# A graph attention layer: row gathers of 127 rows, and one more gather for the 128th

### Which function is being tuned?

```python
h = jnp.maximum(_layernorm(x), 0.0)                  # x: 12500 x 128
h = (h @ W_node.T).reshape(12500, 4, 32)
e = (edge_attr_64 @ W_edge.T).reshape(400000, 4, 32)
att = jnp.sum(jnp.concatenate([h[src], h[dst], e], -1) * a, -1)
att = jnp.where(att > 0, att, 0.2 * att)
m = jnp.maximum(segment_max(att, dst), 0.0)
ex = jnp.exp(att - m[dst])
denom = segment_sum(ex, dst) + (400000 - deg)[:, None] * jnp.exp(-m)
w = ex / denom[dst]
return x + segment_sum(w[:, :, None] * h[src], dst).reshape(12500, 128)
```

### What does the change do?

Each row gather covers runs 0 to 126. For run 127, SP loads the chunk's 25 source indices into 25 partitions, one more gather on GpSimd brings these 25 rows into a buffer of their own, and SP moves them into partition 127 of the row buffer. VectorE also waits for that move.

```diff
--- before.py
+++ after.py
@@ -27,6 +27,7 @@
 CHUNK = 25
 SLOTS = CHUNK + 1
 CUT = 16
+FULL = 127
 GROUP = 7
 OUT_GROUP = 7
 EPS = 1e-5
@@ -156,6 +157,8 @@
         seed_c = sb("seed_c", [P, 2, CHUNK, H])
         feat_c = sb("feat_c", [P, 2, PAIRS, P])
         rows = sb("rows", [P, 2, CHUNK, W])
+        left_i = sb("left_i", [CHUNK, 2], I32)
+        left = sb("left", [CHUNK, 2, W])
         keep = sb("keep", [P, H, SLOTS])
         seed_s = sb("seed_s", [P, H, SLOTS])
         tgt_s = sb("tgt_s", [P, H, SLOTS])
@@ -230,6 +233,7 @@
             sem("edge_step"), sem("tail_diag"), sem("tail_spread"), sem("same_ready"), sem("tail_ready"), sem("tail_end_in"), sem("tail_step"))
         run_seed_in, staged, seed_out, seeds_ready = sem("run_seed_in"), sem("staged"), pair("seed_out"), sem("seeds_ready")
         src_in, dstc_in, seed_in, feat_in, rows_in, end_in = pair("src_in"), pair("dstc_in"), pair("seed_in"), pair("feat_in"), pair("rows_in"), sem("end_in")
+        left_ids_in, left_in, left_out = pair("left_ids_in"), pair("left_in"), pair("left_out")
         carries, scores_ready, kept, seeded, tgt_filled, added, scored, leaked, floored, topped = (
             sem("carries"), sem("scores_ready"), sem("kept"), sem("seeded"), sem("tgt_filled"), sem("added"), sem("scored"), sem("leaked"),
             sem("floored"), sem("topped"))
@@ -315,6 +319,7 @@
             def load_ids(t, b):
                 sp.dma_start(src_c[:, b, :], src[:, bass.ds(t * CHUNK, CHUNK)]).then_inc(src_in[b], 16)
                 sp.dma_start(dst_c[:, b, :], dst_runs[:, bass.ds(t * CHUNK, SLOTS)]).then_inc(dstc_in[b], 16)
+                sp.dma_start(left_i[:, b:b + 1], src[FULL:P, bass.ds(t * CHUNK, CHUNK)].rearrange("o c -> c o")).then_inc(left_ids_in[b], 16)
 
             def load_feats(t, b):
                 sp.dma_start(feat_c[:, b, :, :].rearrange("p i e -> p (i e)"), feats[bass.ds(t * P, P), :]).then_inc(feat_in[b], 16)
@@ -364,7 +369,18 @@
                     load_feats(t, b)
                 sp.dma_start(seed_c[:, b, :, :], seeds_v[:, bass.ds(t * (CHUNK * H), CHUNK * H)].rearrange("p (c h) -> p c h", h=H)).then_inc(seed_in[b], 16)
 
-            pairwise(sp, T, load_chunk, store_running, lag=2)
+            def place_left(t, b, before):
+                sp.wait_ge(left_in[b], 16 * (before + 1))
+                sp.dma_start(rows[FULL:P, b, :, :], left[:, b, :]).then_inc(left_out[b], 16)
+
+            def load_and_place(t, b, before):
+                load_chunk(t, b, before)
+                if not (isinstance(t, int) and t == 0):
+                    place_left(t - 1, 1 - b, before if b else before - 1)
+                if isinstance(t, int) and t == T - 1:
+                    place_left(t, b, before)
+
+            pairwise(sp, T, load_and_place, store_running, lag=2, after=2)
             store_running(T, T % 2, T // 2)
 
 
@@ -435,10 +451,15 @@
                 pool.wait_ge(src_in[b], 16 * (before + 1))
                 pool.sem_inc(pool_past, 1)
                 last = isinstance(t, int) and t == T - 1
+                pool.wait_ge(left_ids_in[b], 16 * (before + 1))
+                pool.sem_inc(pool_past, 1)
+                at_least(pool, left_out[b], 16 * before)
+                pool.sem_inc(pool_past, 1)
+                gather(left[:, b, :], table, left_i[:, b:b + 1]).then_inc(left_in[b], 16)
                 for c in range(CUT if last else CHUNK):
-                    gather(rows[:, b, c, :], table, src_c[:, b, c:c + 1]).then_inc(rows_in[b], 16)
+                    gather(rows[0:FULL, b, c, :], table, src_c[0:FULL, b, c:c + 1]).then_inc(rows_in[b], 16)
                 for c in range(CUT if last else CHUNK, CHUNK):
-                    gather(rows[:, b, c, :], table, src_c[:, b, c:c + 1]).then_inc(end_in, 16)
+                    gather(rows[0:FULL, b, c, :], table, src_c[0:FULL, b, c:c + 1]).then_inc(end_in, 16)
 
             def gather_and_seed(t, b, before):
                 gather_chunk(t, b, before)
@@ -812,6 +833,7 @@
                     dve.wait_ge(rows_in[src_b], 16 * (CHUNK * came + CUT))
                 else:
                     dve.wait_ge(rows_in[src_b], 16 * CHUNK * (came + 1))
+                dve.wait_ge(left_out[src_b], 16 * (came + 1))
                 rows_h = rows[:, src_b, lo:hi, :].rearrange("p c (h w) -> p h w c", h=H)
                 dve.tensor_tensor(att_t, att_t, rows_h[:, :, HD, :], ALU.add).then_inc(scored, 1)
                 dve.wait_ge(scored, t + 1)
```

### What does the profiler show before the change?

How to read it: one execution, slowest core, us unless ns; L and a number is a source line. 1 busy time by engine, 2 the same in 40 slices (tenths; PEclk the granted TensorE clock), 3 DMA queues, 4 the chain that set the end, 5 groups by cost and what they waited for, 6 DMA issues and landing times.

```text
span 4347.5 us, 19395 instructions
## 1 busy us (share of the span) xinstructions
PE 781.7 (18%) x3576; PEld 763.9 (18%) x3576; DVE 2324.4 (53%) x2930; ACT 1298.1 (30%) x927; POOL 3257.6 (75%) x3435
## 2 busy tenths in 40 slices
PE   4101212121212121111112121212121211111110
PEld 4101212121212121111112121212121211111110
DVE  7115555555646465555555555556464655555553
ACT  3203333232323232323232333323232323232320
POOL 6777777777777777777777777777777777777757
PEclk8555555555555555555555555555555555555555
DMA  6414444444444444444444444444444444444444
GB/s 190 142 24 128 152 128 151 129 146 134 142 138 138 142 133 148 128 152 128 152 128 152 127 152 128 147 133 143 137 140 141 135 145 128 152 127 152 128 140 141
DMA packets 224224, 597.83 MB, mean 138 GB/s; under 512 B 118529, under 2 KB 131329, under 8 KB 207569
## 3 DMA queue, kind: packets, MB, share of 16 engines
q1 hardware_dynamic: 113104, 366.56, 23.2%
q0 software_dynamic: 111104, 231.13, 20.4%
HBM read 359.85 MB, written 237.57 MB: 137 GB/s over the span
## 4 chain that ended last, share of the span: by engine, by line
POOL 52%; issue 22%; DMA 11%; ACT 8%; DVE 5%; PE 1%; SPq 1%; POOLq 0%; ACTq 0%; DVEq 0%
POOL rows L388 48%; DMA src_c<-in_src 7%; ACT dump L596 7%; DMA rows<-table,src_c 3%; POOL seeds L391 2%; POOL dump L388 1%; PE banks L482 1%; DMA dump<-running,last_idx 1%; DVE xn L715 1%; SPq L357 0%; PE banks L475 0%; DVE top L771 0%; DVE att L816 0%; ACT expd L580 0%; DVE expd L836 0%
## 5 line engine op out<-in xcount | busy, mean ns | idle before, releaser
L388 POOL DMA_INDIRECT rows<-table,src_c x3125 | 2960.7, 947 | 955.9 <-issue 935.1
L518 PE MATMUL banks<-wscore,feat_c 128*128 128x8 f32 x3250 | 714.5, 362 | 3314.8 <-DVE banks L842 3292.5
L518 PEld LDWEIGHTS banks<-wscore,feat_c 128*128 128x128 f32 x3250 | 702.7, 331 | 3326.8 <-DVE banks L842 3133.8
L771 DVE TENSOR_TENSOR_SCAN sums<-fade_w,banks 128x3432 f32<-128x3432 f32 (+1 forms) x126 | 913.4, 7249 | 4.3
L816 DVE TENSOR_TENSOR att<-att,rows 128x100 f32<-128x100 f32 (+1 forms) x126 | 43.7, 347 | 1601.3 <-DMA rows<-table,src_c 1601.2
L580 ACT ACTIVATE expd<-expo 128x100 f32<-128x100 f32 (+1 forms) x126 | 36.0, 286 | 2606.7 <-DVE expo L831 2606.7
L596 ACT ACTIVATE dump<-sums 128x3300 f32<-128x3300 f32 (+1 forms) x126 | 773.9, 6142 | 0.3 <-DVE sums L771 0.3
L842 DVE TENSOR_TENSOR banks<-rows,banks 128x3300 f32<-128x3300 f32 (+1 forms) x126 | 765.2, 6073 | 0.0
L588 ACT ACTIVATE fade_w<-fade 128x3432 f32<-128x3432 f32 (+1 forms) x126 | 383.4, 3043 | 83.4 <-DVE fade L838 83.4
L388 POOL DMA_INDIRECT dump<-running,last_idx x98 | 100.6, 1027 | 31.7 <-issue 27.4
L391 POOL DMA_INDIRECT seeds<-seed_val,seed_idx x98 | 95.2, 971 | 29.9 <-issue 29.9
(11 more groups left out here) (140 smaller groups left out, 740.8 us busy)
## 6 DMA issues: line engine op xcount, KB each, us to landing
running<-dump SPq DMA_DIRECT2D x124, 1700.0 KB, 6.5
feat_c<-in_feats SPq DMA_DIRECT2D x125, 832.0 KB, 7.9
rows<-table,src_c POOLq DMA_INDIRECT x3125, 2.5
rows<-in_x SPq DMA_DIRECT2D x21, 448.0 KB, 3.9
table<-tab SPq DMA_DIRECT2D x14, 462.0 KB, 4.9
out<-fade_w SPq DMA_DIRECT2D x14, 448.0 KB, 4.6
seeds<-blank SPq DMA_DIRECT2D x5, 1250.0 KB, 12.7
seed_c<-seeds SPq DMA_DIRECT2D x125, 50.0 KB, 7.6
```

Of the source, the lines that this page charges most:

```text
L388: return pool.indirect_dma_start(to, None, rows_of, bass.IndirectOffsetOnAxis(ap=idx, axis=0))
L518: last = pe.matmul(banks[:, 7, SCORES + i * 2 * H:SCORES + (i + 1) * 2 * H], feat_c[:, b, i, :], wscore[:, :, :].rearrange("p a h -> p (a ...
L771: return dve.tensor_tensor_scan(dst_ap, factors, plus, 0.0, ALU.mult, combine)
```

### How fast was the old version?

| | value |
|---|---|
| time, median of 3 | 4345.97 us (4342.32 to 4346.07) |
| profiled execution, its own time | 4349.26 us |
| its span | 4347.5 us |
| GpSimd (POOL) busy | 3257.6 us (75%) |
| VectorE (DVE) busy | 2324.4 us (53%) |
| ScalarE (ACT) busy | 1298.1 us (30%) |
| TensorE (PE) busy | 781.7 us (18%) |
| HBM traffic | 137 GB/s over the span |

### Did it help?

The edit cost 177.0% of the run time.

The kernel takes 12035.64 us (median of 3, 12034.5 to 12038.08) against 4345.97 us: 2.770 times as long, with a 95% interval of 2.764 to 2.777. The profiled span grew from 4347.5 to 12036.1 us.

A forecast was written before the change was run, and what follows sets the result against it. The prediction took GpSimd's issuing in the gather stage as the bound: 25 x 0.11 us saved less 1.0 for the new gather is 1.75 us a chunk, 220 us off, with some latency lost about 4130 us, range 3830 to 4490.

The forecast's parts named there:

- What bounds the kernel: Gather stage: bound by GpSimd's issuing, 3125 row gathers of 0.947 us with 0.306 us of issue before each.
- The added gather: GpSimd: one more gather of 25 rows a chunk, 157 us in 125 chunks at full price, 78 at half.
- the forecast's sum: Per chunk on GpSimd: 25 x 0.11 less 1.0 for the new gather is 1.75 us, 220 us off.
- That 127 rows go to one engine: Row gathers: 127 rows don't divide evenly over 16 engines and may all go to one; a condition, no row shows it.
- GpSimd fills one list of row descriptors instead of sixteen: Row gathers on GpSimd: if one engine gets all rows, less list filling, assumed to take 0.11 us off each gather.
- This slack takes it: Row landings: moving 127 rows takes some 4.1 us, not 2.5; some 10 us between index landing and first gather absorbs it.
- The rival for slower: Row gathers: price is per row, 127 cost what 128 did, new gather adds about 0.9 us a chunk: 4460 us; slower 0.45.

The follow-up runs named there:

- room_1_5: The changed kernel with dynamic_dma_scratch_size set to 24576, a size the change leaves unset; 10866.22 us.
- small_rows: The changed kernel, but from the third chunk on the 127-row gathers fetch 16 bytes a row from the target-score table instead of 528; 11298.1 us.
- cover122: The changed kernel, but from the third chunk on each row gather covers 122 runs instead of 127; 7259.22 us.

### Why was the prediction wrong?

It forecast 4130 us, in a range of 3830 to 4490, and the kernel took 12036.

**What bounds the kernel: right.** GpSimd's issuing sets the time before and after; its row gathers, the waits before them and the added gather together explain 7688.3 of the 7688.6 us by which the span grew.

**The added gather: right, near the top of its range.** It was put at 78 to 157 us; 125 gathers of 25 rows took 115.1 us and 43.2 us of issue, 158.3 together, just above it: 1.27 us a chunk, where the forecast's sum took 1.0. They take 0.921 us each, nearly as long as one of 128 rows (0.947).

**That 127 rows go to one engine: right, as far as the data goes.** The forecast had it as a condition that no row before showed. The trace of the kernel after fits it: the 127 rows of a gather come in 15 packets of 8 rows and one of 7, mostly one packet at a time (81% of the time, against 11% before), its other packets are 4-byte entries alone, and a gather lands 7.6 us after its issue, not 2.5.

**"GpSimd fills one list of row descriptors instead of sixteen": this step failed, and with it the saving of 0.11 us a gather.** No row before showed how many lists it fills. By the packet records after it fills sixteen still, and the fifteen without data get 127 entries of 4 bytes each (15 x 15 packets of 32 bytes and 15 of 28), so a gather has 16 x 127 = 2032 entries where it had 16 x 8 = 128. The longer lists are the main cause of the measured time: a gather went from 0.947 to 2.542 us, which costs 4983 us. With one run fewer in each row gather (126 = 14 x 9, so lists of 9 entries) and all the rest of the change in place the kernel took 4713.88 us and a gather 0.98 us. With 122 runs (2 x 61, lists of 61) a gather took 1.658 us and the kernel 7259. From lists of 8 over 61 to 127 the price rises along a line, 0.0134 us for each entry that the lists are longer. With 127 rows of 16 bytes instead of 528 a gather stayed at 2.540 us, though GpSimd's queue carried only 176304 packets instead of 865104, so the price goes by the length of the lists, not by the bytes or packets moved. As all sixteen lists were always of one length, no run tells whether the price is that of the one long list or of the sixteen together.

**"This slack takes it": this step failed too.** The later landing was to be hidden by the 10 us that lay between an index load and its gathers. No row gather did wait for its indices (all 3503.3 us before them are "issue"), so it wasn't the buffers that ran out; the room for the lists fits, as room_1_5 shows by its counts. After seven gathers of 127 GpSimd waits some 5 to 10 us, until all that it issued has landed, three times a chunk, which makes up the other 2547 us. With the scratch size set to 24576, and nothing else changed, eleven gathers went through between waits, 1173 us of them went away, and the kernel took 10866 us. The forecast also set 4.1 us for the moving alone against the 2.5 us that a landing took from its issue before; from issue it came to 7.6. Fewer bytes shorten these waits (730 us less at 16 bytes a row, where a gather landed after 5.5 us) but don't move them.

**The rival for slower, 127 rows at the price of 128 and 4460 us: wrong in the same step.** It too took the price of a gather to go by its rows. The rows before couldn't have told: every gather in them has 128 rows, so they show that the bytes don't set the price, and leave open whether it goes by rows, by lists or by the length of the longest. The forecast filled that gap with a saving of its own that no row shows, and on the other side it went no further than a price by rows.

What stays open is why the count of seven starts again at each chunk, where the 25-row gather stands and the gathers begin to signal another semaphore. In the last chunk, whose last nine gathers signal a third one, the third wait stood before the 24th gather, the eighth of these nine, and not before the 22nd, though no 25-row gather stands between. With 122 rows the last chunk's wait stood before the first of these nine, so a new semaphore alone doesn't spare the wait. No run isolated this.

### What carries over to other kernels?

Choose the number of rows of an indirect transfer on GpSimd by how it divides over the sixteen DMA engines: what counts is the longest share (8 for 128 rows, 9 for 126, 61 for 122, 127 for 127), as by the packet counts all sixteen lists are filled to that length, and one row more took a gather from 0.982 us (126) to 2.542 (127). Where a row can be added, the full 128 is the better way: 128 rows took 0.947 us and 127 took 2.542 (no other multiple of 16 was run). When a profile shows a cost for one shape only, a forecast for another shape needs a bound on the bad side as wide as what isn't known, or one measurement.

### What did the runs show of the hardware that wasn't expected?

A gather's price goes by its longest list, whatever the number of lists that hold rows: 0.921 us with five lists of 5 (25 rows), 0.947 with sixteen of 8 (128 rows), 0.982 with fourteen of 9 (126 rows), 1.658 with two of 61 (122 rows) and 2.542 with one of 127, while 127 rows of 16 and of 528 bytes cost the same.

Waits for room in the lists show as "issue", without a releaser. Their regular place gives them away (after 7, 11 or 16 gathers, for lists of 127, of 127 with the scratch size at 24576, and of 61), and so does their end: GpSimd went on about 1 us after the last packet of its queue (medians of 0.9 to 1.3 us in these kernels), when none was in flight.

VectorE was touched as well. Two small operations ahead of the scan for the running maximum, which took 0.226 and 0.206 us (medians before), took 1.313 and 1.282 us. The first of them, before and then after (ns, smallest, median, largest):

```profile
L821 DVE COPY att_s<-top x126: 171/226/249, 304.1 to 4185.6; 128x4 f32<-128x4 f32 x126
```

```profile
L843 DVE COPY att_s<-top x126: 172/1313/1791, 367.8 to 11874.1; 128x4 f32<-128x4 f32 x126
```

Both of them on the page after:

```profile
L843 DVE COPY att_s<-top 128x4 f32<-128x4 f32 x126 | 155.0, 1230 | 4.3
L844 DVE TENSOR_SCALAR att_s<-att 128x100 f32<-128x100 f32 (+1 forms) x126 | 151.3, 1201 | 0.0
```

Their neighbours, the scan itself among them (0.375 us), did not lengthen. It is one wait, seen in both records: they start 0.08 us apart and end 0.05 us apart. In 124 of the 126 cases the copy ended 4 to 14 ns before the gather that GpSimd was then at, which reads as VectorE held until GpSimd was done with it. In small_rows, where the copy started 2.11 us into a gather of 2.540 us (medians), it took 0.415 us and mostly ended 26 to 30 ns before the gather. Not every gather holds it: in cover122, where it started 0.42 us into a gather of 1.658 us, it took 0.171 us and ended some 1.07 us before the gather. What makes the difference, no run isolated. It is off the path here.
